# Linear attention over sixteen elements: one element per step in a loop, or two per step written out

**Trace summary.** The page is one execution under the profiler, slowest core; times in us unless marked ns, Lnnn a source line. Parts: engine busy times, 40 slices in busy tenths (PEclk is TensorE's granted clock), DMA queues, the critical chain, the costliest instruction groups (busy, mean ns, idle before and its releaser), DMA issues.

```text
span 980.0 us, 21056 instructions
## 1 busy us (share of the span) xinstructions
PE 763.4 (78%) x7069; PEld 622.6 (64%) x7069; DVE 574.6 (59%) x1586; ACT 511.0 (52%) x1341; POOL 412.7 (42%) x603
## 2 busy tenths in 40 slices
PE   4656999999999678899928778999898872079950
PEld 3544677777777464399914467888888860079940
DVE  3865566677665361356536748667777754036545
ACT  2434577776666245377714435556655533046642
POOL 3245354555553317645522204343333334754533
PEclk9976899999999758999967989999999975579975
DMA  6205000000000036841130010111110151141131
GB/s 183 56 0 213 1 2 2 3 1 3 1 2 2 1 107 225 290 116 34 36 97 1 1 52 26 49 50 48 48 46 26 47 154 45 54 118 44 37 96 58
DMA packets 47010, 58.16 MB, mean 59 GB/s; under 512 B 5014, under 2 KB 37356, under 8 KB 46668
## 3 DMA queue, kind: packets, MB, share of 16 engines
q1 hardware_dynamic: 41516, 42.22, 14.1%
q0 software_dynamic: 4544, 9.38, 3.0%
q10 hardware_dynamic: 864, 5.45, 1.3%
HBM read 33.04 MB, written 24.00 MB: 58 GB/s over the span
## 4 chain that ended last, share of the span: by engine, by line
PE 60%; DVE 13%; issue 8%; DMA 8%; POOL 6%; ACT 4%; SPq 1%; DVEq 0%; POOLq 0%; ACTq 0%
PE bank L1716 7%; PE bank L1726 7%; PE bank L807 5%; PE bank L795 5%; PE bank L844 3%; PE bank L1343 3%; POOL slots_in L1897 3%; DMA ctx_rows<-in_ctx 3%; PE bank L1377 3%; PE bank L1672 3%; PE bank L1360 2%; PE bank L1329 2%; PE bank L791 2%; PE bank L882 1%; DVE probs L1486 1%
## 5 line engine op out<-in xcount | busy, mean ns | idle before, releaser
L979 POOL TENSOR_SCALAR_AFFINE_SELECT probs<-probs 128x512 f32<-128x512 f32 x128 | 79.6, 635 | 103.0 <-ACT probs L894 102.5
L1460 POOL TENSOR_TENSOR probs<-probs,den 128x512 f32<-128x512 f32 x64 | 65.7, 1039 | 127.1 <-DVE den L1497 127.1
L1910 POOL DMA_INDIRECT slots_out<-tile_y,tile_rows x78 | 78.0, 1000 | 84.9 <-DVE tile_y L2115 82.0
L1021 DVE TENSOR_REDUCE peakw<-bank 128x4 f32<-128x512 f32 x128 | 82.4, 685 | 50.9 <-PE bank L795 50.6
L1867 ACT ACTIVATE hidden<-bank,w 128x128 f32<-128x128 f32 x312 | 89.1, 369 | 40.3 <-DVE w L2109 38.0
L894 ACT ACTIVATE probs<-bank 128x512 f32<-128x512 f32 x128 | 73.0, 597 | 71.1 <-PE bank L807 71.1
L1716 PE MATMUL bank<-tileT,w 128*128 128x128 f32 x624 | 85.3, 281 | 0.6 <-ACT tileT L1859 0.6
L1726 PE MATMUL bank<-w,hidden 128*128 128x128 f32 x624 | 83.4, 278 | 0.0
L1897 POOL DMA_INDIRECT slots_in<-m_rows,slot x64 | 61.9, 966 | 50.9 <-DVE slot L2057 32.0
L1716 PEld LDWEIGHTS bank<-tileT,w 128*128 128x128 f32 x624 | 78.3, 197 | 2.3 <-ACT tileT L1859 1.2
L2102 DVE COPY w<-experts 128x512 f32 x78 | 34.5, 443 | 75.7 <-PE bank L1716 49.5
(11 more groups left out here) (340 smaller groups left out, 1840.2 us busy)
## 6 DMA issues: line engine op xcount, KB each, us to landing
v_ahead<-v_keep SPq DMA_DIRECT2D x16, 512.0 KB, 3.1
v_wide<-v_ahead SPq DMA_DIRECT2D x16, 512.0 KB, 3.6
slots_in<-spare ACTq DMA_DIRECT2D x2, 2535.0 KB, 11.3
tile_rows<-slots_in SPq DMA_DIRECT2D x8, 520.0 KB
w_rows<-in_L_ffn_fc_w SPq DMA_DIRECT2D x16, 256.0 KB, 3.3
pairs<-slots_out SPq DMA_DIRECT2D x16, 256.0 KB, 3.3
experts<-in_L_ffn_W SPq DMA_DIRECT2D x16, 256.0 KB, 5.4
slots_out<-tile_y,tile_rows POOLq DMA_INDIRECT x78
```

Source lines behind the costliest of these rows:

```text
L979: nc.gpsimd.affine_select(out=pr, in_=pr, compare_op=ALU.is_ge, fill=0.0, base=0, pattern=[[0, HG], [1, P]], channel_multiplier=-1).then_i ...
L1021: nc.vector.tensor_reduce(spread[:, :, g, 0:2], quarters(g % 2).rearrange("p (v j) k -> p v j k", v=2), AX.X, ALU.max).then_inc(NS["peaks" ...
L1460: nc.gpsimd.tensor_tensor(probs[p1][:, hs, :], probs[p1][:, hs, :], den[p1][:, hs].unsqueeze(2).to_broadcast([P, HG, P]), ALU.mult).then_i ...
L1910: nc.gpsimd.indirect_dma_start(slots_out[s.layer], bass.IndirectOffsetOnAxis(tile_rows[:, t, P:P + 1].bitcast(U32), 0), tile_y[t % SEND][: ...
```

**Timings so far.**

| | before |
|---|---|
| median of three runs | 985.57 us (982.64 to 987.63) |
| the profiled execution's own time | 981.69 us |
| its span | 980.0 us |
| TensorE matmul busy | 763.4 us (78%) |
| VectorE busy | 574.6 us (59%) |
| ScalarE busy | 511.0 us (52%) |
| GpSimd busy | 412.7 us (42%) |
| mean granted TensorE clock | 0.887 of full speed |

**Task.**

```python
DIM = 128
HEADS = 16
HEAD_DIM = DIM // HEADS

def _feature_map(t):
    return jax.nn.elu(t) + 1.0
b, n, _ = x.shape
qkv = x @ w_qkv.T
q, k, v = jnp.split(qkv, 3, axis=-1)
...
q = _feature_map(q)
k = _feature_map(k)
kv = jnp.einsum('bhnd,bhne->bhde', k, v)
out = jnp.einsum('bhnd,bhde->bhne', q, kv)
k_sum = k.sum(axis=2)
normalizer = jnp.einsum('bhnd,bhd->bhn', q, k_sum)
out = out / (normalizer[..., None] + 1e-06)
out = out.transpose(0, 2, 1, 3).reshape(b, n, DIM)
return out @ w_out.T
```

**Change tried.** A step now holds two elements (a pair), and the eight pairs are written out in thirteen steps instead of a loop. On VectorE and ScalarE most operations cover both elements at once, 256 or 512 columns where they had 128 or 256; bn_stats, bn_aggr and the normalising stay one per element. TensorE has the same matmuls, two of each kind in a row with one semaphore increment. Epsilon is added on VectorE, where GpSimd did it, and the statistics of a pair are made one step earlier. Normalising comes first in VectorE's step, and TensorE's output product comes last in its step. The two widest tiles lie in buffers of the earlier attention (`kmask`). Below are the new lines with their surroundings; of the removed ones, which the listing above has, few are repeated.

```diff
-        lin_raw = [hb(f"lin_raw{p}", [P, 2, P]) for p in range(2)]
-        lin_neg = [hb(f"lin_neg{p}", [P, 2, P]) for p in range(2)]
-        lin_exp = [hb(f"lin_exp{p}", [P, 2, P]) for p in range(2)]
-        lin_qk = [hb(f"lin_qk{p}", [P, 2, P]) for p in range(2)]
-        lin_v = [hb(f"lin_v{p}", [P, 2, P]) for p in range(2)]
-        lin_kv = [hb(f"lin_kv{p}", [P, 2 * P]) for p in range(2)]
+        lin_raw = [kmask[p][:, :, :].rearrange("p (j s) d -> p j s d", j=2) for p in range(2)]
+        lin_neg = [kmask[2 + p][:, :, :].rearrange("p (j s) d -> p j s d", j=2) for p in range(2)]
+        lin_exp = [hb(f"lin_exp{p}", [P, 2, 2, P]) for p in range(2)]
+        lin_qk = [hb(f"lin_qk{p}", [P, 2, 2, P]) for p in range(2)]
+        lin_v = [hb(f"lin_v{p}", [P, 2, 2, P]) for p in range(2)]
+        lin_kv = [hb(f"lin_kv{p}", [P, 2, 2, P]) for p in range(2)]
+        lin_normed = [hb(f"lin_normed{p}", [P, 2, P]) for p in range(2)]
+        lin_qT = [hb(f"lin_qT{p}", [P, 2, P]) for p in range(2)]
+        lin_merged = [hb(f"lin_merged{p}", [P, 2, P]) for p in range(2)]
+        lin_mT = [hb(f"lin_mT{p}", [P, 2, P]) for p in range(2)]
+        lin_stats = hb("lin_stats", [P, 2, 2, 6])
+        lin_moments = hb("lin_moments", [P, 2, 2, 2])
+        lin_var = hb("lin_var", [P, 2, 2])
+        lin_rstd = hb("lin_rstd", [P, 2, 2])
+        lin_den = hb("lin_den", [P, 2, 2, H])
+        lin_den1 = hb("lin_den1", [P, 2, 2, H])
...
-        LINEAR = (-3, 4, 12, 17)
         N_LINEAR = 4
+        NPAIR = NB // 2
+        LINEAR = range(-3, NPAIR + 2)
+
+        def pair_there(c):
+
+            return 0 <= c < NPAIR
         def pe_linear(pe):
+            for i in LINEAR:
+                if pair_there(i + 2):
+                    c = i + 2
+                    pe.wait_ge(LA["turned"], c + 1)
+                    if c:
+                        pe.wait_ge(LA["v"], c)
+                    for j in range(2):
+                        mm = nc.tensor.matmul(bank[:, 1 + j, 0:3 * P], bothT[c % 2][:, j, :], turned[:, A1_QKV:A1_QKV + 3, :],
+                                              start=True, stop=True)
+                    mm.then_inc(LA["qkv_ps"], 1)
+                if pair_there(i + 1):
+                    c = i + 1
+                    pe.wait_ge(LA["mapped"], c + 1)
+                    pe.wait_ge(LA["v"], c + 1)
+                    if c:
+                        pe.wait_ge(LA["kv"], c)
+                        pe.wait_ge(LA["qT"], c)
+                    for j in range(2):
+                        mm = nc.tensor.matmul(bank[:, 3, 2 * P * j:2 * P * (j + 1)], lin_qk[c % 2][:, j, 1, :],
+                                              lin_v[c % 2][:, j, :, :], start=True, stop=True)
+                    mm.then_inc(LA["kv_ps"], 1)
+                    for j in range(2):
+                        mm = nc.tensor.transpose(quarters(4)[:, j, :], lin_qk[c % 2][:, j, 0, :], ident[:, :])
+                    mm.then_inc(LA["qT_ps"], 1)
+                if pair_there(i):
+                    c = i
+                    pe.wait_ge(LA["kv"], c + 1)
+                    pe.wait_ge(LA["qT"], c + 1)
+                    if c:
+                        pe.wait_ge(LA["merged"], c)
+                    for j in range(2):
+                        mm = nc.tensor.matmul(bank[:, 5, 2 * P * j:2 * P * (j + 1)], lin_qT[c % 2][:, j, :],
+                                              lin_kv[c % 2][:, j, :, :], start=True, stop=True)
+                    mm.then_inc(LA["att_ps"], 1)
+                if pair_there(i - 1):
+                    c = i - 1
+                    pe.wait_ge(LA["merged"], c + 1)
+                    if c:
+                        pe.wait_ge(LA["mT"], c)
+                    for j in range(2):
+                        mm = nc.tensor.transpose(quarters(6)[:, j, :], lin_merged[c % 2][:, j, :], ident[:, :])
+                    mm.then_inc(LA["mT_ps"], 1)
+                if pair_there(i + 3):
+                    c = i + 3
+                    pe.wait_ge(LA["normed"], c + 1)
+                    if c:
+                        pe.wait_ge(LA["turned"], c)
+                    for j in range(2):
+                        mm = nc.tensor.transpose(quarters(0)[:, j, :], lin_normed[c % 2][:, j, :], ident[:, :])
+                    mm.then_inc(LA["turned_ps"], 1)
+                if pair_there(i - 2):
+                    c = i - 2
+                    pe.wait_ge(LA["mT"], c + 1)
+                    if c:
+                        pe.wait_ge(LA["done"], c)
+                    for j in range(2):
+                        mm = nc.tensor.matmul(quarters(7)[:, j, :], lin_mT[c % 2][:, j, :], turned[:, A1_O, :], start=True,
+                                              stop=True)
+                    mm.then_inc(LA["out_ps"], 1)
         def act_linear(act):
             after_previous(act, N_LINEAR)
+            for i in LINEAR:
+                if pair_there(i + 2):
+                    c = i + 2
+                    act.wait_ge(LA["qkv_ps"], c + 1)
+                    if c >= 2:
+                        act.wait_ge(LA["mapped"], c - 1)
+                        act.wait_ge(LA["kv_ps"], c - 1)
+                    nc.scalar.activation(lin_raw[c % 2][:, :, :, :].rearrange("p j s d -> p j (s d)"), bank[:, 1:3, 0:2 * P],
                                          ACT.Copy).then_inc(LA["raw"], 1)
+                    nc.scalar.activation(lin_v[c % 2][:, :, 0, :], bank[:, 1:3, 2 * P:3 * P], ACT.Copy).then_inc(LA["v"], 1)
...
+                if pair_there(i + 2):
+                    nc.scalar.activation(lin_exp[c % 2][:, :, :, :], lin_neg[c % 2][:, :, :, :], ACT.Exp).then_inc(LA["exps"], 1)
...
+                if pair_there(i - 1):
...
+                if pair_there(i + 3):
+                    c = i + 3
+                    act.wait_ge(LA["turned_ps"], c + 1)
...
+                    nc.scalar.activation(bothT[c % 2][:, :, :], quarters(0)[:, 0:2, :], ACT.Copy).then_inc(LA["turned"], 1)
...
         def pool_linear(pool):
             after_previous(pool, N_LINEAR)
+            nc.gpsimd.memset(lin_v[0][:, :, 1, :], 1.0)
+            nc.gpsimd.memset(lin_v[1][:, :, 1, :], 1.0)
             nc.gpsimd.tensor_copy(block_of[:, :].rearrange("p (h d) -> p h d", d=HD),
                                   head_of[:, :].unsqueeze(2).to_broadcast([P, H, HD])).then_inc(LA["map_chain"], 1)
+            for c in range(NPAIR):
+                pool.wait_ge(LA["stat"], c + 1)
+                nc.gpsimd.tensor_tensor(lin_rstd[:, c % 2, :], lin_var[:, c % 2, :], minus_half[:, 0:2],
+                                        ALU.pow).then_inc(LA["rstd"], 1)
         def dve_linear(dve):
             after_previous(dve, N_LINEAR)
             dve.wait_ge(LA["map_chain"], 1)
+            def statistics(c):
+                p = c % 2
+                for j in range(2):
+                    ins = nc.vector.bn_stats(lin_stats[:, p, j, :], x[:, 2 * c + j, :])
+                ins.then_inc(LA["pool_chain"], 1)
+                dve.wait_ge(LA["pool_chain"], 2 * c + 1)
+                for j in range(2):
+                    ins = nc.vector.bn_aggr(lin_moments[:, p, j, :], lin_stats[:, p, j, :])
+                ins.then_inc(LA["pool_chain"], 1)
+                dve.wait_ge(LA["pool_chain"], 2 * c + 2)
+                nc.vector.tensor_scalar(lin_var[:, p, :], lin_moments[:, p, :, 1], EPS, None, ALU.add).then_inc(LA["stat"], 1)
+
+            statistics(0)
+            for i in LINEAR:
+                if pair_there(i + 3):
+                    c = i + 3
+                    p = c % 2
+                    dve.wait_ge(LA["rstd"], c + 1)
+                    if c >= 2:
+                        dve.wait_ge(LA["turned_ps"], c - 1)
+                    for j in range(2):
+                        ins = nc.vector.tensor_scalar(lin_normed[p][:, j, :], x[:, 2 * c + j, :], lin_moments[:, p, j, 0:1],
+                                                      lin_rstd[:, p, j:j + 1], ALU.subtract, ALU.mult)
+                    ins.then_inc(LA["normed"], 1)
+                    if pair_there(c + 1):
+                        statistics(c + 1)
+                if pair_there(i + 2):
+                    c = i + 2
+                    dve.wait_ge(LA["raw"], c + 1)
+                    if c >= 2:
+                        dve.wait_ge(LA["exps"], c - 1)
+                    nc.vector.tensor_scalar(lin_neg[c % 2][:, :, :, :], lin_raw[c % 2][:, :, :, :], 0.0, None,
+                                            ALU.min).then_inc(LA["negative"], 1)
+                if pair_there(i + 1):
+                    c = i + 1
+                    dve.wait_ge(LA["kv_ps"], c + 1)
+                    if c >= 2:
+                        dve.wait_ge(LA["att_ps"], c - 1)
+                    nc.vector.tensor_tensor(lin_kv[c % 2][:, :, :, :].rearrange("p j s d -> p (j s) d"), quarters(3),
+                                            block_of[:, :].unsqueeze(1).to_broadcast([P, 4, P]), ALU.mult).then_inc(LA["kv"], 1)
```

(126 more changed lines are left out.)

**Outcome.** The edit saved 1.2% of the run time.

The changed kernel took 972.52 us, the median of four runs (970.65 to 975.16), beside 985.5 us of the kernel before (also four runs, 982.64 to 987.63): a ratio of 0.9884, with a 95% interval of 0.9858 to 0.9911, so 1.2% faster. The profiled execution took 970.65 us, its span is 968.9 us.

A forecast was written before the change was run, and what follows sets the result against it. The prediction took a ring of dependent operations to bound linear attention; steps of 33.6 us, filling and draining 18.5 and clock 2.5 made 54.6 in place of 64.4 us, so the kernel 975.5 us, range 969 to 981.

The forecast's parts named there:

- the stage was bound by one ring and by no engine: Linear attention: a ring of dependent operations bounds the 3.33 us step; VectorE about 2.45 and TensorE 2.54 us busy an element.
- The prediction's ring: Linear attention: each normed stands behind the previous element's clamp, which stands behind that element's product and copy; 3.33 us an element.
- pairs shorten the ring's cost per element: Linear attention: each pass of the ring carries two elements; with normed first, 4.8 us a pair where two took 6.66.
- VectorE would then set the step, at 4.8 us: Steady step of linear attention: VectorE 4.1 us busy plus 0.7 of waits, 4.8 us a pair.
- VectorE would save 0.9 us a pair by seven wider operations: VectorE in linear attention: seven operations double their columns, 0.42 us for 256 against 0.69 for 512, saving about 0.9 together.
- the 4.1 predicted: VectorE's busy time per pair: 4.9 us less about 0.9 for wider operations, plus some 0.15 for adding epsilon.
- filling and draining would take 18.5 us and the low clock 2.5 more: Linear attention outside its steady steps: filling and draining 18.5 us instead of 14.5, and 2.5 us for the low starting clock.
- The sum: Linear attention stage: seven steps of 4.8 us (33.6), filling and draining 18.5, clock 2.5; 54.6 in place of 64.4 us.
- the clock could stay low and make the stage longer: Strongest way to a slower end: low clock all stage, stage 80 us or more, kernel about 1000 us; slower given 0.03.
- Writing out the loop has no term in the sum: Linear attention's loop: the prediction gave no time to writing it out; its sum has steps, filling and draining, and clock.

**Why the prediction came out right, and which of its steps did not.**

The main cause, as measured: before the change the linear attention ran at the pace of rings of dependent operations, 3.31 us for each element, with TensorE and VectorE busy three quarters of the time. The change opens the rings by its order and passes two elements at a time; a pair then takes 4.47 us in place of 6.62, and TensorE, busy 14.75 of 15 us, sets that pace. The stage fell from 64.4 to 51.6 us, 12.8 us, beside 13.0 us between the kernels' medians (985.5 and 972.5 us).

- **That the stage was bound by one ring and by no engine: half right.** No engine was full. The prediction's ring goes from normalising over a transpose, a copy, the product for q, k and v, another copy, the clamp and the block product to the next normalising. It is in the chain of waits, at 3.33 us, but only in every other pass. The passes between, 3.30 us, go from normalising over the rest of VectorE's step and the next element's statistics to GpSimd's power, which releases the next normalising; the prediction did not have this ring. With the loop written out and nothing else changed, it alone set the step, 3.22 us. The new order opens both, as it also makes the statistics a step earlier: with only the order changed, still one element per step in the loop, a step took 2.72 us and the kernel 0.9924 of the time before. How much each ring's opening is worth was not measured, as no run opened only one.
- **That pairs shorten the ring's cost per element: right.** With two elements per step in the old order the prediction's ring stood in the chain of waits again, but at 4.73 us for two elements, and the kernel took 0.991. After two such passes the chain was TensorE's own program with a copy of 0.39 us that nothing covered, 4.86 us a pair. In the changed kernel the output product lies over that copy: 4.47. Order and pairs alone save 7.2 and 9.6 us in the stage, together 12.8; by steady steps a pair takes 5.44 us with the order, 4.73 to 4.86 with pairs and 4.47 with both, so much of what one saves is not left for the other to save.
- **That VectorE would then set the step, at 4.8 us: wrong.** TensorE sets it, at 4.47, and that 4.8 lies so near is partly luck, as it was reckoned for another engine. In the changed kernel TensorE is busy 14.75 of 15 us, and a product of 0.86 us done twice in each pair lengthened the step by 0.87 us, to 5.34. The prediction had both numbers at hand and compared them badly: it put VectorE at 4.8 us, yet TensorE, by its own 2.54 us an element, at 5.1 us a pair, which would have been the higher of the two. Neither figure was a floor. Busy time counts from start to end of each operation, and operations that follow without a wait overlap (the product for q, k and v of a pair has 1.56 us in the record, and the next one starts 1.40 us after it), so by the profile's records TensorE's busy time per pair went from 5.1 to 4.4 us with the same matmuls.
- **That VectorE would save 0.9 us a pair by seven wider operations: mis-sized.** With those seven operations split again, two elements still in a step, VectorE's busy time rose by 0.3 us a pair, and the step stayed TensorE's 4.47 us. The stage was 1.5 us longer, 0.8 in one early step in which the granted clock differed, 0.7 while draining. Reckoning with single durations, 0.42 us for 256 columns and 0.69 for 512, overlooks that the operation behind one of 0.42 us starts 0.34 us after it, if it is independent. VectorE's busy time per pair fell from 4.9 to 3.6 us (12.13 / 15 x 4.47), further than the 4.1 predicted; with the seven operations split it still was 3.9 (13.22 / 15 x 4.47), so about 1.0 of the 1.3 came without the width. Fewer waits between operations are part of that: at one element per step, other work put into VectorE's waits alone took its busy time for two elements from 4.9 to 4.4 us. How the rest divides was not measured.
- **That filling and draining would take 18.5 us and the low clock 2.5 more: near.** 51.6 less seven steps of 4.47 leaves 20.3 us. The sum came to 54.6 us and the stage took 51.6: seven steps of 0.33 us too much, and 0.7 in the rest.
- **That the clock could stay low and make the stage longer: it did not.** The granted clock was 0.50 of full speed, the lower of its two levels, until TensorE stood idle behind its first products (517.6 to 520.4 us). It was 1.00 from 518 to 521 us, 0.50 again from 522 to 524 with TensorE busy throughout, and 1.00 from 526 us on, as in the kernel before.
- **Writing out the loop has no term in the sum: right.** With the loop written out and nothing else the kernel took 1.0008 of the time before.

The Trainium skill, page "VectorE: DVE Perf Modes", section "The DRAIN you can't avoid", says that eight copies took as long with a semaphore after each as with one after the last. The trace agrees as far as raising a semaphore goes: the block product, which raises one, took 0.42 us, and an independent operation started 0.34 us after it. Waiting for the result is what costs here: bn_aggr, which waits for bn_stats (0.28 us), started 0.43 us after it. The page "Perfetto Trace Analysis" of the Trainium skill, section "Optimizing Scalar/DVE Operations", says that larger operations can improve throughput if the engine is saturated. The trace agrees from the other side: VectorE was not the full engine (12.13 of 15 us), and the step was 4.47 us with wide and with split operations alike.

What stays open: how much each of the two rings was worth by itself, and what sets 2.7 us at one element per step. Two limits lie side by side there. VectorE waits for its own results, and TensorE waits 0.36 to 0.39 us for the copy of the normalised tile, which stands last in ScalarE's step. With VectorE's waits filled by other work the step stayed at 2.70 us, so the second limit is real; that it alone remained is read from the trace, and a kernel with both taken away at one element per step was not run.

**What to carry to other kernels.**

Where no engine is full, follow one element around until it meets its successor: the ring found so has a length, and either an order that takes it off the in-order queue of an engine, or two elements per pass, shortens the step until the next limit. Follow the chain of waits over several passes: here two rings took turns at 3.33 and 3.30 us, and by the trace opening the first alone would have met the second. Look for the next limit among all engines before naming it, and take an engine's floor from the starts of operations that run back to back, not from busy time in a stretch with waits. Gains of two such remedies overlap (7.2 and 9.6 us of the stage gave 12.8), so the cheaper one may be enough: the order alone, at one element per step, had more than half. An order still matters when pairs have filled an engine: a copy of 0.39 us laid under the output product took the pair from 4.86 to 4.47 us.

**What the hardware showed that was not expected.**

- Busy time is not work: the same matmuls of a pair took TensorE 5.1 us busy with gaps and 4.4 without; on VectorE other work put into its waits cut the busy time of the same operations from 13.42 to 12.19 of 15 us at the same step.
- The granted clock returned to full speed at different times in kernels whose start of the stage is alike. With the order alone changed, its mean was 0.65 in the window from 520 to 528 us, so it rose about 17 us after the stage's start; with VectorE's waits filled as well, the mean was 0.93 and it rose about 11 us after it. Two of the early steps took 2.6 us less for it, which is as much as an experiment was after. So the gains in the stage (7.2, 9.6 and 12.8 us) can each be off by such an amount, and steps were compared where the clock was 1.00.
